# Projecting the second attention's queries and branch three's keys with (dimension, head) on the rows

## The chip, the cores and the metric

The program runs on one core of a Trainium2 chip. The metric is the device time of one execution in microseconds (us), lower is better. The core has TensorE (PE, matrix products, into the eight banks of PSUM), VectorE (DVE), ScalarE (ACT), GpSimd (POOL) and SyncE (SP, which here only issues transfers). Each engine works through its own list of instructions in order, and semaphores tie the lists together.

## What is computed

Thirty-two sequences of 256 tokens and 128 channels go through attention A (16 heads of 8), a feed-forward layer, attention B, and the feed-forward layer again. The change touches attention B alone, and there the queries `q` (for all three branches) and the keys `kw` of branch three:

```python
nq = _rms(x @ w_cq, g_qnorm)                                  # (B, T, 96)
q_nope = (nq @ w_dq_nope).reshape(B, T, N_HEAD, NOPE)          # 16 heads x 32
q_rope = _rope((nq @ w_dq_rope).reshape(B, T, N_HEAD, ROPE_D)) # 16 heads x 64
q = jnp.concatenate([q_nope, q_rope], axis=-1)
kw = (x @ w_wink).reshape(B, T, N_HEAD, NOPE + ROPE_D)
kw = jnp.concatenate([kw[..., :NOPE], _rope(kw[..., NOPE:])], axis=-1)
a1 = _attn(q, k1, v1, causal=True)      # all 256 keys, k1's rope part shared by the heads
a2 = _attn(q, ks, vs, causal=False)     # 32 selected tokens
a3 = _attn(q, kw, vw, causal=True)
out = (g0 * a1 + g1 * a2 + g2 * a3) @ w_proj
```

`_rope` turns the halves (x1, x2) of the 64 rope dimensions into (x1 cos - x2 sin, x1 sin + x2 cos), with angles by token and dimension.

## The kernel before

The sequences are pipelined by hand. A turn of the loop does attention A, the first feed-forward and B's small projections for one sequence, most of attention B for the one before, and the end of B and the second feed-forward for the one before that: 34 turns, of which 32 carry attention B. Within a turn every engine walks one written table, `ORDER` (L66), of steps such as `B_q:3`. A step's parts on PE, DVE, ACT, POOL and SP have the same name, and each engine does those parts that it has. Nothing is reordered while it runs, so the table fixes what is queued behind what. `B_q:3` is the fourth `B_q` step.

PE fills PSUM banks that ACT or DVE empties: two banks `by_act`, two `by_dve`, used in turn, and a step that fills one waits until the step two places before it in that pair has been emptied (`fill`). Two more pairs, `sq` and `sk`, hold scores: `A_max`, `B_max1`, `B_max3` (row maxima, reduced by DVE, L1081) and `A_t`, `B_t1`, `B_t3` (transposed scores, exponentials by ACT, L916). `B_m1` and `B_m3` turn the maxima and send them by a small transfer of SP into a row of `qT`, ahead of `B_t1` and `B_t3`. `B_pv1` and `B_pv3` multiply by the values; DVE takes a reciprocal and a product and adds into `osum`. `B_pv2` adds branch two. `B_out` projects `osum` and so waits for the last of these.

The heads' operands are `qT`, `k1T` and `kwT`: 96 rows (64 rope dimensions, then 32 others), by head and token. `q` and `kw` come like this, for each group `g` of four heads and each half `tb` of the tokens, so in eight `B_q` and eight `B_w` steps:

- PE multiplies with the tokens on the rows: `project_heads` (L606), one matmul of 4 x 96 = 384 columns into a `by_dve` bank.
- DVE multiplies the bank by cosines into `full` (384 wide, L1156) and its rope part, halves swapped, by sines into `swapped` (256 wide, L1159). `full` is a ring of four.
- POOL adds `swapped` into `full` (L1384).
- PE turns the four heads' [128, 96] pieces with the identity (steps `B_qT`, `B_wT`, L611), after waiting for POOL, and ACT copies the bank into `qT` or `kwT` (L891).

For `k1T` the projection with the weights' columns on the rows stands already: `B_kn` (two steps, L697) gives rows of (head, dimension) by token for two groups in one bank, two matmuls of 256 columns, and ACT copies each head's 32 rows by itself (L950, four copies a step). Its rope part is one for all heads: `B_krT` turns it, ACT empties it, and SP copies it to the heads with four transfers of 256 KB (`spread_keys`, L458), for which `B_max1` waits.

Other steps that the prediction names: `B_krope` and `A_norm` open DVE's turn, `B_out` and `F1_norm` follow; a norm sends its variance to POOL for a power (L1362) and waits for it. `A_qkv` and `A_split` make attention A's operands; `A_m` turns its maxima.

Of the kernel before, what the change touches and what calls it, by code (L numbers as in the profile page):

```python
# [56 lines left out]
def steps(text):  # L57
# [10 lines left out]
    B_qT:1 A_split:0 B_keep A_qkv:1 B_max1:0 A_split:1 B_qT:2 A_turn:0 B_v:1 B_rank A_turn:1 F1_h:0 B_max1:1
    A_turn:2 A_turn:3 B_q:4 B_qT:3 A_turn:4 B_max1:2 B_q:5 B_max1:3 A_turn:5 B_pos B_max1:4 A_turn:6 A_turn:7
    B_q:6 F1_h:1 B_sel A_max:0 A_max:1 B_qT:4 B_w:0 F1_h:2 B_qT:5 B_qT:6 A_max:2 A_max:3 B_wT:0 A_max:4 A_max:5  # L70
    A_max:6 A_max:7 B_q:7 A_max:8 B_kn:1 A_max:9 A_max:10 A_max:11 B_vw:1 B_qT:7 A_m B_max1:5 B_max1:6 F1_out
    A_t:0 B_max1:7 A_t:1 B_w:1 A_t:2 B_max1:8 B_max1:9 B_gate A_t:3 A_t:4 B_max1:10 B_wT:1 A_t:5 B_max1:11 B_ks
    B_w:2 B_m1 A_t:6 B_w:3 A_pv:0 B_wT:2 B_w:4 B_max3:0 B_soft B_t1:0 B_t1:1 B_t1:2 B_vs A_t:7 B_ksT A_t:8
    B_wT:3 B_max3:1 A_t:9 B_max3:2 A_t:10 B_w:5 A_t:11 B_max3:3 B_t1:3 B_max3:4 B_pv1:0 A_pv:1 B_t1:4 B_w:6 A_o
    B_t1:5 B_wT:4 B_wT:5 B_w:7 B_t1:6 A_yT B_max3:5 B_pv1:1 B_wT:6 B_wT:7 B_t1:7 B_max3:6 A_out B_t1:8 B_s2T:0
    F0_norm B_pv1:2 B_max3:7 B_s2T:1 B_t1:9 B_max3:8 F0_xT B_t1:10 B_max3:9 B_max3:10 F0_h:0 B_max3:11 F0_h:1
# [1377 lines left out]
```

## Time and profile before

| | us |
|---|---|
| median of 3 runs | 3939.57 (3938.28 to 3942.3) |
| the profiled execution | 3939.4 |
| its span in the profile | 3937.6 |
| PE busy | 3718.3 |
| DVE busy | 2990.3 |
| ACT busy | 1816.0 |
| POOL busy | 697.3 |

### The profile page before, as it was taken

The page shows a single profiled execution, that of the slowest core. Times are in us where ns is not written, and L with a number is a line of the kernel's source. Part 1 is how long each engine was busy: PE and PEld are TensorE (multiplying, and loading weights), DVE is VectorE, ACT ScalarE, POOL GpSimd, SP SyncE. Part 2 cuts the span into 40 slices and gives each one's busy share as a digit, 9 for nine tenths or more (in the row PEclk, how much of TensorE's full clock was granted, in tenths as well). Part 3 has the DMA queues.
Part 4 walks back from the last instruction along what each step waited for, and adds up shares of the span by engine and source line. Part 5 has one row for each costly group of instructions (what it writes and reads, how often), then busy time and mean ns, then how long its engine had stood idle before and what let it go on. Part 6 is the DMA issues. An engine that isn't in the chain of part 4 may idle for free.

```text
span 3937.6 us, 80986 instructions
## 1 busy us (share of the span) xinstructions
PE 3718.3 (94%) x32567; PEld 2672.5 (68%) x32887; DVE 2990.3 (76%) x6833; ACT 1816.0 (46%) x3244; POOL 697.3 (18%) x1288
## 2 busy tenths in 40 slices
...
GB/s 53 13 14 4 15 15 13 14 15 4 15 15 14 14 15 4 15 15 14 14 15 4 15 14 15 13 15 5 15 13 15 14 15 4 15 13 15 13 14 4
DMA packets 71007, 53.28 MB, mean 14 GB/s; under 512 B 17200, under 2 KB 70192, under 8 KB 70640
## 3 DMA queue, kind: packets, MB, share of 16 engines
...
## 4 chain that ended last, share of the span: by engine, by line
PE 85%; DVE 7%; ACT 4%; issue 3%; POOL 1%; DMA 1%; SPq 1%; DVEq 0%; POOLq 0%; ACTq 0%
PE sk L556 20%; PE by_dve L573 9%; PE by_dve L606 9%; PE sq L540 7%; PE sq L543 5%; PE by_act L611 5%; PE by_act L646 4%; PE sk L559 4%; PE by_dve L622 2%; PE by_act L590 2%; PE by_dve L629 2%; PE by_dve L623 2%; ACT k1T L950 2%; PE by_act L771 2%; PE by_act L697 1%
## 5 line engine op out<-in xcount | busy, mean ns | idle before, releaser
L916 ACT ACTIVATE probs<-sk 128x512 f32<-128x512 f32 x1152 | 683.7, 596 | 830.7 <-PE sk L559 697.8
L1384 POOL TENSOR_TENSOR full<-full,swapped 128x256 f32<-128x256 f32 x512 | 373.1, 729 | 1719.9 <-DVE swapped L1159 1715.6
L1081 DVE TENSOR_REDUCE negs_b<-sq 128x2 f32<-128x512 f32 (+1 forms) x768 | 518.9, 686 | 128.5 <-PE sq L543 113.0
L1110 DVE RECIPROCAL rb<-by_dve 128x256 f32<-128x256 f32 x256 | 449.4, 1756 | 99.3 <-PE by_dve L573 96.6
L1156 DVE TENSOR_TENSOR full<-by_dve,cosx 128x384 f32<-128x384 f32 x512 | 284.2, 555 | 214.1 <-PE by_dve L606 89.4
L556 PE MATMUL sk<-qT,k1T 128*128 128x128 f32 (+1 forms) x2048 | 402.9, 330 | 0.0
L556 PE MATMUL sk<-qT,kwT 128*128 128x128 f32 (+1 forms) x2048 | 396.7, 331 | 1.6 <-DMA qT<-shift_b 1.6
L1362 POOL TENSOR_TENSOR rstd<-var,minus_half 128x2 f32<-128x2 f32 (+1 forms) x161 | 123.0, 764 | 1367.7 <-DVE var L1069 907.4
L543 PE MATMUL sq<-mask_q,ident_h 128*128 128x256 bf16 (+1 forms) x1152 | 360.8, 313 | 0.0
L559 PE MATMUL sk<-mask_k,ident_h 128*128 128x256 bf16 (+1 forms) x1152 | 356.7, 310 | 0.0
L556 PEld LDWEIGHTS sk<-qT,k1T 128*128 128x128 f32 x2048 | 311.2, 191 | 49.9 <-issue 19.5
L556 PEld LDWEIGHTS sk<-qT,kwT 128*128 128x128 f32 x2048 | 307.9, 191 | 51.1 <-issue 12.7
L611 PE MATMUL by_act<-ident,full 128*96 128x128 f32 x2048 | 294.1, 274 | 2.7 <-ACT k1T L950 1.6
L1081 DVE TENSOR_REDUCE negs_a<-sq 128x2 f32<-128x512 f32 (+1 forms) x384 | 252.0, 687 | 45.8 <-PE sq L543 42.5
L611 PEld LDWEIGHTS by_act<-ident,full 128*96 128x96 f32 x2048 | 229.2, 126 | 58.5 <-issue 19.7
L606 PE MATMUL by_dve<-wlora,nT 96*128 96x384 f32 x512 | 218.3, 508 | 25.8 <-DVE qk L1195 23.5
L950 ACT ACTIVATE k1T<-by_act 32x512 f32<-32x512 f32 x256 | 150.2, 587 | 158.9 <-PE by_act L697 156.7
L573 PE MATMUL by_dve<-probs,ones 128*32 128x256 f32 (+1 forms) x4096 | 213.3, 326 | 0.0
L1159 DVE TENSOR_TENSOR swapped<-by_dve,sinx 128x256 f32<-128x256 f32 x512 | 212.6, 415 | 0.0
L606 PE MATMUL by_dve<-wwink,xnT_b 128*128 128x384 f32 x512 | 210.7, 493 | 0.0
L891 ACT ACTIVATE kwT<-by_act 96x512 f32<-96x512 f32 x256 | 145.1, 593 | 97.9 <-PE by_act L611 97.1
L891 ACT ACTIVATE qT<-by_act 96x512 f32<-96x512 f32 x256 | 147.9, 590 | 80.8 <-PE by_act L611 75.5
...
## 6 DMA issues: line engine op xcount, KB each, us to landing
k1T<-shift_b SPq DMA_DIRECT2D x128, 256.0 KB, 4.7
x<-L_attn_a_x SPq DMA_DIRECT2D x32, 128.0 KB, 2.1
out<-y SPq DMA_DIRECT2D x32, 128.0 KB, 1.8
...
```

What stands on the lines that cost most here:

```text
L543: pe.matmul(diagonal, ident_h[:, :], mask_q[:, :].unsqueeze(1).broadcast_to((P, len(hs), P)), start=False, stop=True, skip_group_check=Tru ...
L556: pe.matmul(b[:, j * w:(j + 1) * w], use["key"][0:k, h, kb * P:(kb + 1) * P], use["q"][0:k, h, T - w:T], start=(j == 0), stop=False, skip_ ...
L559: pe.matmul(diagonal, ident_h[:, :], mask_k[:, :].unsqueeze(1).broadcast_to((P, len(hs), P)), start=False, stop=True, skip_group_check=Tru ...
L573: mm = pe.matmul(b[VD * j:VD * (j + 1), sums * T + tb * P:(sums + 1) * T], stationary, weights, start=(tb == 0), stop=(tb == 1), skip_grou ...
L606: filled(pe.matmul(b[0:rows, 0:G * DB], lhsT, w[:, G * g:G * g + G, :], start=True, stop=True))
L611: mm = pe.transpose(bank_of(name, n)[0:DB, j * P:(j + 1) * P], src(j), ident[:, :])
L891: act.activation(dst, src(bank_of(name, n)), ACT.Copy).then_inc(s["act_used"], 1)
L916: act.activation(probs[:, slot_of_probs(use["t"], g), t, :], sk[n % 2][:, :], ACT.Exp, scale=use["scale"]).then_inc(s["probs"], 1)
L1081: dve.tensor_reduce(dst[:, int(m % PIECES > 0), first + hs[0]:first + hs[-1] + 1], sq[n % 2][:, :].rearrange("p (j w) -> p j w", w=w), AX_ ...
L1110: then(dve.reciprocal(rd, b[:, T:2 * T]))
L1156: dve.tensor_tensor(dst, v, cosines.unsqueeze(1).broadcast_to((P, G, DB)), ALU.mult)
L1384: pool.tensor_tensor(dst, dst, swapped[:, begun("roped", (name, n)) % 2, :, :], ALU.add)\
```

## The change

The rope parts are projected with (dimension, head) on the rows and the tokens along the free axis. For a group of four heads one matmul gives the first halves (32 dimensions x 4 heads = 128 rows, 256 tokens) and one the second halves, both into one `by_dve` bank: `project_group`, steps `B_q:0` to `B_q:3` and `B_w:0` to `B_w:3`. DVE makes two products of the whole bank, 512 wide, with tables that hold sin, cos and -sin for each row and token (`turns`), POOL adds them, and SP sends the two halves with two transfers of 128 KB to the heads' rows of `qT` or `kwT` (`heads_in`). The other 32 dimensions come as in `B_kn`: steps `B_qn:0`, `B_qn:1`, `B_wn:0`, `B_wn:1`, two matmuls of 256 columns, four copies by ACT. `B_qT` and `B_wT` are gone. The ring `full` has two places (8 KB a row in all, 6 KB before); DVE waits for the landing of the step two before it in the ring. PE waits for the landings at the first `B_max1`, `B_max3` and `B_s2T` of a group. The weights are laid out for this on the host. `mean_of` is dropped for `ones`, with 1/T in the exponential's scale, and `ov` shares the memory of `qk`. `ORDER` is another table; two lines of it stand here.

```diff
-    B_krope B_v:0 B_q:0 B_kn:0 A_norm B_out B_qT:0 B_krT B_q:1 A_xT F1_norm A_qkv:0 B_q:2 B_vw:0 B_q:3 F1_xT
+    B_krope A_norm B_qn:0 B_out B_q:0 F1_norm B_krT A_xT B_v:0 B_vw:0 A_qkv:0 B_q:1 B_kn:0 A_split:0 A_qkv:1
...
-RING = 4
+RING = 2
...
+                def heads_in(name, g, dst, sem):
+
+                    sp.wait_ge(*at(i, "roped", done("roped", name, g)))
+                    for half in range(2):
+                        sp.dma_start(dst[NOPE * half:NOPE * (half + 1), G * g:G * g + G, :],
+                                     full[:, ring_of(name, g), half, 0, :]).then_inc(s[f"{sem}{g}"], 16)
...
-                def project_heads(name, n, g, lhsT, w, rows, needs=None):
-                    b = fill(name, n, needs)
-                    filled(pe.matmul(b[0:rows, 0:G * DB], lhsT, w[:, G * g:G * g + G, :], start=True, stop=True))
...
-                def turn_roped(name, n, source):
-                    fill(name, n)
-                    pe.wait_ge(*at(i, "roped", done("roped", source, n)))
-                    turn_heads(name, n, lambda j: full[:, ring_of(source, n), j, :])
+                def project_group(name, g, w, xT, needs):
+
+                    b = fill(name, g, needs)
+                    for part in range(2):
+                        mm = pe.matmul(b[:, part * T:(part + 1) * T], w[:, g, part, :], xT, start=True, stop=True)
+                    filled(mm)
+
+                def project_nope(name, n, w, xT, needs):
+
+                    b = fill(name, n, needs)
+                    for g in range(2 * n, 2 * n + 2):
+                        mm = pe.matmul(b[:, g % 2 * T:(g % 2 + 1) * T], w[:, g, 2, :], xT, start=True, stop=True)
+                    filled(mm)
...
-                        taken("B_wT", 2 * (m // PIECES) + 1)
+                        g = m // PIECES
+                        pe.wait_ge(*at(i, f"w_in{g}", 32))
+                        taken("B_wn", g // 2)
...
-                        taken(*max([("B_qT", 2 * g + 1), ("B_kn", g // 2)], key=ORDER.index))
+                        pe.wait_ge(*at(i, f"q_in{g}", 32))
+                        taken(*max([("B_qn", g // 2), ("B_kn", g // 2)], key=ORDER.index))
...
+                def turn_group(name, g):
+                    before_it = RING_STEPS.index((name, g)) - RING
+                    if before_it >= 0:
+                        other, m = RING_STEPS[before_it]
+                        dve.wait_ge(*at(i, f"{'q' if other == 'B_q' else 'w'}_in{m}", 32))
+                    b = full_bank(name, g)[:, :].rearrange("p (k t) -> p k t", k=2)
+                    products = full[:, ring_of(name, g), :, :, :]
+                    dve.tensor_tensor(products[:, 0, :, :], b, turns[:, 1:3, :], ALU.mult)
+                    empties(dve.tensor_tensor(products[:, 1, :, :], b, turns[:, 0:2, :], ALU.mult))
...
+                def add_products(name, g):
+
+                    pool.wait_ge(*at(i, *emptied(name, g)))
+                    products = full[:, ring_of(name, g), :, :, :]
+                    pool.tensor_tensor(products[:, :, 0, :], products[:, :, 0, :], products[:, :, 1, :], ALU.add)\
+                        .then_inc(s["roped"], 1)
```

**PE, the seam between two turns.** Before, from `B_nT` to the next turn's `B_krT`; L704 is `B_v`, L606 `B_q`, L697 `B_kn`, L836 `B_out`, L611 `B_qT`:

```order
L528 MATMUL by_act<-ident,nrm 128x128 x2
L800 MATMUL by_dve<-p2T,vsel 128x256 x2
L679 MATMUL by_act<-xnT_b,wimp_all 128x256
L704 MATMUL by_act<-wkv_all,nT 128x512
L606 MATMUL by_dve<-wlora,nT 128x384
L697 MATMUL by_act<-nT,wkv_all 128x256 x2
L836 MATMUL by_dve<-wproj,osum 128x128 x8
L611 MATMUL by_act<-ident,full 96x128 x4
L523 LDWEIGHTS ident_h
L713 MATMUL by_act<-ident,kr 64x128 x2
```

After, from `B_nT` on; L580 is `B_pv3:3`, L685 `B_imp`, L811 `B_pv2:1`, L622 `B_qn:0`, L850 `B_out`, L615 `B_q:0`:

```order
L535 MATMUL by_act<-ident,nrm 128x128 x2
L580 MATMUL by_dve<-probs,vw 32x256 x4
L580 MATMUL by_dve<-probs,vw 32x128 x4
L580 MATMUL by_dve<-probs,ones 32x256 x4
L580 MATMUL by_dve<-probs,ones 32x128 x4
L685 MATMUL by_act<-xnT_b,wimp_all 128x256
L811 MATMUL by_dve<-p2T,vsel 128x256 x2
L622 MATMUL by_act<-nT,wlora 128x256 x2
L850 MATMUL by_dve<-wproj,osum 128x128 x8
L615 MATMUL by_dve<-nT,wlora 128x256 x2
L530 LDWEIGHTS ident_h
L720 MATMUL by_act<-ident,kr 64x128 x2
```

`B_pv3:3` has moved behind `B_nT`, and only `B_qn:0` stands between `B_pv2:1` and `B_out`, where `B_v:0`, `B_q:0` and `B_kn:0` stood (and `B_imp`).

**SP, one turn.** Before, from the k1T copies on (L447 stores y, L435 loads x, L452 sends the shifts):

```order
L458 DMA k1T<-shift_b 64x4x256 x4
L447 DMA out<-y 128x2x128
L452 DMA qT<-shift_b 1x16x256
L435 DMA x<-L_attn_a_x 128x2x128
L452 DMA qT<-shift_b 1x16x256
```

After, from the turn's first transfer on:

```order
L463 DMA qT<-full 32x4x256 [waits s_roped]
L463 DMA qT<-full 32x4x256
L456 DMA k1T<-shift_b 64x4x256 [waits s_act_used]
L456 DMA k1T<-shift_b 64x4x256 x3
L463 DMA qT<-full 32x4x256 [waits s_roped]
L463 DMA qT<-full 32x4x256
L463 DMA qT<-full 32x4x256 [waits s_roped]
L463 DMA qT<-full 32x4x256
L463 DMA kwT<-full 32x4x256 [waits s_roped]
L463 DMA kwT<-full 32x4x256
```

Sixteen transfers a turn have come in, and the first pair, with its wait for POOL, stands ahead of the k1T copies.

**PE, behind A_m.** Before, from `F1_out` (L629) on: L556 with qTa is `A_t`, L540 `B_max1`, L606 `B_w:1`:

```order
L629 MATMUL by_dve<-wdown,hT 128x128 x6
L556 MATMUL sk<-qTa,kTa 128x128 x4
L559 MATMUL sk<-mask_k,ident_h 128x512
L540 MATMUL sq<-k1T,qT 128x256 x2
L543 MATMUL sq<-mask_q,ident_h 128x2x128
L556 MATMUL sk<-qTa,kTa 128x256 x2
L559 MATMUL sk<-mask_k,ident_h 128x2x128
L606 MATMUL by_dve<-wwink,xnT_b 128x384
L556 MATMUL sk<-qTa,kTa 128x256 x2
L559 MATMUL sk<-mask_k,ident_h 128x2x128
```

After, from `F1_out` (L635) on:

```order
L635 MATMUL by_dve<-wdown,hT 128x128 x6
L563 MATMUL sk<-qTa,kTa 128x128 x4
L566 MATMUL sk<-mask_k,ident_h 128x512
L547 MATMUL sq<-k1T,qT 128x256 x2
L550 MATMUL sq<-mask_q,ident_h 128x2x128
L563 MATMUL sk<-qTa,kTa 128x256 x2
L566 MATMUL sk<-mask_k,ident_h 128x2x128
L547 MATMUL sq<-k1T,qT 128x256 x2
L550 MATMUL sq<-mask_q,ident_h 128x2x128
L563 MATMUL sk<-qTa,kTa 128x256 x2
L566 MATMUL sk<-mask_k,ident_h 128x2x128
```

`B_w:1` has left the place between two `A_t`, and a `B_max1`, which DVE must reduce, stands there.

## Rows read from the trace of the kernel before

**Rows 1.** The page's first part: busy us (share of the span) and instructions of each engine

```profile
PE 3718.3 (94%) x32567; PEld 2672.5 (68%) x32887; DVE 2990.3 (76%) x6833; ACT 1816.0 (46%) x3244; POOL 697.3 (18%) x1288
```

**Rows 2.** Source view of L679: count, ns min/median/max, first and last start us, form

```profile
L679 PE MATMUL by_act<-xnT_b,wimp_all x64: 379/379/635, 146.5 to 3820.0; 128*128 128x256 f32 x64
```

**Rows 3.** Windows of one turn: PE, PEld, DVE, ACT, POOL busy; clock, DMA share, GB/s

```profile
2164.00:2205.00 41.00, 38.28 (x242) 24.69 (x252) 34.31 (x91) 21.72 (x36) 13.53 (x29) 1.00 0.14 27
2205.00:2282.35 77.35, 76.65 (x776) 58.23 (x775) 58.09 (x123) 34.73 (x66) 8.23 (x11) 1.00 0.02 6
```

**Rows 4.** Timeline of PE at a turn's start: start us, us, engine, line

```profile
2161.85 0.44 PE L528 MATMUL by_act<-ident,nrm 128*128 128x128 f32 x2
...
2164.06 1.13 PE L704 MATMUL by_act<-wkv_all,nT 128*128 128x512 f32 x2 [0.47 <-ACT imp L891]
2165.02 0.81 PE L606 MATMUL by_dve<-wlora,nT 96*128 96x384 f32 x2
2165.67 1.03 PE L697 MATMUL by_act<-nT,wkv_all 128*128 128x256 f32 x4
2166.53 1.95 PE L836 MATMUL by_dve<-wproj,osum 128*128 128x128 f32 x16
...
2174.15 0.91 PE L606 MATMUL by_dve<-wlora,nT 96*128 96x384 f32 x2 [0.78 <-DVE qk L1195]
...
2175.12 0.60 PE L611 MATMUL by_act<-ident,full 128*96 128x128 f32 x4
2175.56 0.81 PE L635 MATMUL by_dve<-wqkv,xnT 128*128 128x384 f32 x2
2176.49 0.39 PE L540 MATMUL sq<-k1T,qT 96*128 96x128 bf16 x4
```

**Rows 5.** Groups by line and shape, PE: xcount, busy us, mean ns, idle before

```profile
L611 PE MATMUL by_act<-ident,full 128*96 128x128 f32 x2048 | 294.1, 274 | 2.7 <-ACT k1T L950 1.6 <-POOL full L1384 0.9 <-ACT qT L891 0.2
...
L606 PE MATMUL by_dve<-wlora,nT 96*128 96x384 f32 x512 | 218.3, 508 | 25.8 <-DVE qk L1195 23.5 <-DVE hT L1177 1.4 <-ACT vw L891 0.7
...
L697 PE MATMUL by_act<-nT,wkv_all 128*128 128x256 f32 x256 | 66.7, 383 | 0.0
```

**Rows 6.** Timeline of DVE, the same turn

```profile
2164.83 0.69 DVE L1132 TENSOR_TENSOR osum<-by_dve,osum 128x512 f32<-128x512 f32 x1
2165.44 0.28 DVE L1266 TENSOR_TENSOR kr<-small,cosx 128x128 f32<-128x128 f32 x1
...
2166.96 0.48 DVE L1063 BATCH_NORM_STATS2 stats<-x 128x6 f32<-128x128 f32 x2
...
2169.26 0.42 DVE L1182 TENSOR_TENSOR x<-by_dve,x_old 128x256 f32<-128x256 f32 x1
...
2185.71 0.55 DVE L1156 TENSOR_TENSOR full<-by_dve,cosx 128x384 f32<-128x384 f32 x1
2186.17 0.42 DVE L1159 TENSOR_TENSOR swapped<-by_dve,sinx 128x256 f32<-128x256 f32 x1
2186.50 0.68 DVE L1081 TENSOR_REDUCE negs_b<-sq 128x2 f32<-128x512 f32 x1
...
2207.59 1.29 DVE L1081 TENSOR_REDUCE negs_b<-sq 128x2 f32<-128x512 f32 x2
```

**Rows 7.** Groups by line and shape, POOL and ACT

```profile
L1384 POOL TENSOR_TENSOR full<-full,swapped 128x256 f32<-128x256 f32 x512 | 373.1, 729 | 1719.9 <-DVE swapped L1159 1715.6
...
L950 ACT ACTIVATE k1T<-by_act 32x512 f32<-32x512 f32 x256 | 150.2, 587 | 158.9 <-PE by_act L697 156.7
...
L1373 POOL TENSOR_TENSOR rest_k<-qk,kstack 128x128 f32<-128x128 f32 x64 | 32.1, 501 | 5.2
```

**Rows 8.** SP's timeline; landings of L458's copies, 2160 to 2290; issues (KB, us to landing)

```profile
2170.05 3.75 SPq L458 DMA_DIRECT2D k1T<-shift_b  x4
...
DMA to landing us min/median/max: 3.3/4.1/5.8
...
x<-L_attn_a_x SPq DMA_DIRECT2D x32, 128.0 KB, 2.1
```

More of the change, by code:

```diff
@@ L66 @@
 ORDER = steps("""
-    B_krope B_v:0 B_q:0 B_kn:0 A_norm B_out B_qT:0 B_krT B_q:1 A_xT F1_norm A_qkv:0 B_q:2 B_vw:0 B_q:3 F1_xT
[L68 to L76, printed above, removed]
@@ L77 @@
-    B_t1:11 F0_h:2 B_m3 B_s2:0 B_s2:1 B_pv1:3 F0_out B_t3:0 B_t3:1 B_t3:2 B_t3:3 B_norm B_n2:0 B_n2:1 B_t3:4
-    B_t3:5 B_t3:6 B_pv3:0 B_t3:7 B_xT B_pv3:1 B_t3:8 B_p2:0 B_pv3:2 B_p2:1 B_small B_t3:9 B_t3:10 B_rms B_t3:11
-    B_pv2:0 B_pv3:3 B_nT B_pv2:1 B_imp
+    B_krope A_norm B_qn:0 B_out B_q:0 F1_norm B_krT A_xT B_v:0 B_vw:0 A_qkv:0 B_q:1 B_kn:0 A_split:0 A_qkv:1
+    B_max1:0 A_split:1 F1_xT A_turn:0 B_max1:1 F1_h:0 A_turn:1 B_v:1 B_max1:2 B_rank F1_h:1 A_turn:2 A_turn:3
+    B_max1:3 A_turn:4 A_turn:5 A_turn:6 B_q:2 A_turn:7 A_max:0 A_max:1 B_w:0 B_qn:1 A_max:2 A_max:3 B_pos B_kn:1
@@ new lines @@
+    A_max:4 A_max:5 B_q:3 A_max:6 B_sel B_keep A_max:7 F1_h:2 B_vw:1 A_max:8 B_wn:0 A_max:9 A_max:10 A_max:11
+    B_max1:4 B_wn:1 A_m B_max1:5 B_max1:6 F1_out A_t:0 B_max1:7 A_t:1 B_max1:8 A_t:2 B_gate A_t:3 B_max1:9 A_t:4
+    B_max1:10 A_t:5 B_max1:11 B_ks A_t:6 B_m1 B_max3:0 B_vs B_w:1 A_pv:0 B_soft B_max3:1 A_t:7 B_t1:0 B_w:2
+    B_t1:1 B_w:3 A_t:8 A_t:9 B_max3:2 B_ksT B_t1:2 B_max3:3 A_t:10 B_max3:4 A_t:11 B_max3:5 B_t1:3 B_pv1:0
+    B_max3:6 A_pv:1 B_t1:4 B_t1:5 A_o B_t1:6 B_pv1:1 A_yT B_t1:7 A_out B_t1:8 F0_norm B_t1:9 B_max3:7 B_pv1:2
@@ L80 @@
+    B_s2T:0 F0_xT B_max3:8 B_max3:9 B_s2T:1 F0_h:0 F0_h:1 B_max3:10 B_t1:10 B_max3:11 F0_h:2 B_t1:11 B_m3 B_s2:0
+    B_s2:1 B_pv1:3 F0_out B_t3:0 B_n2:0 B_n2:1 B_norm B_t3:1 B_t3:2 B_t3:3 B_t3:4 B_t3:5 B_t3:6 B_pv3:0 B_p2:0
+    B_xT B_pv3:1 B_t3:7 B_p2:1 B_small B_t3:8 B_rms B_t3:9 B_pv2:0 B_t3:10 B_pv3:2 B_t3:11 B_nT B_pv3:3 B_imp
+    B_pv2:1
 """)
@@ L85 @@
 SLOTS = 3
-_ACT = "A_xT A_turn A_pv A_yT F0_xT B_xT B_small B_imp B_nT B_m1 B_m3 B_kn B_v B_krT B_qT B_vw B_wT B_sel B_ksT B_s2T B_p2 F1_xT"
+_ACT = "A_xT A_turn A_pv A_yT F0_xT B_xT B_small B_imp B_nT B_m1 B_m3 B_kn B_v B_krT B_qn B_vw B_wn B_sel B_ksT B_s2T B_p2 F1_xT"
 _DVE = "A_qkv A_m A_out F0_h F0_out B_gate B_q B_w B_pos B_ks B_vs B_out F1_h F1_out " \
@@ L104 @@
     "tanh": {"F0_h": 1, "F1_h": 1},
+    **{f"q_in{g}": {"B_q": 8} for g in range(NG)}, **{f"w_in{g}": {"B_w": 8} for g in range(NG)},
     "roped": dict(B_q=1, B_w=1, B_ks=1), "krope": {"B_krope": 1},
@@ L211, in build @@
         ones = sb("ones", [P, P])
-        mean_of = sb("mean_of", [P, P])
         slots = sb("slots", [P, KEEP])
-        cosx = sb("cosx", [P, TB, DB])
+        cosx = sb("cosx", [P, TB, ROPE])
         sinx = sb("sinx", [P, TB, ROPE])
+        turns = sb("turns", [P, 3, T])
         cosk = sb("cosk", [P, DB])
@@ L765, in b_s2T @@
                 def b_s2T(u):
+                    for g in (2 * u, 2 * u + 1):
+                        pe.wait_ge(*at(i, f"q_in{g}", 32))
+                    taken("B_qn", u)
                     b = fill("B_s2T", u, needs=emptied("B_ksT") if u == 0 else None)
```

122 lines of the change are left out of this document (58 added, 64 removed).

## The prediction

> **What bounds the kernel now.** I read the page's first part first [rows 1]: TensorE (PE) is busy for 94% of the span, VectorE (DVE) for 76%, ScalarE (ACT) for 46%, GpSimd (POOL) for 18%. That says that PE is the bound, but not where. B_imp's matmul stands once in a turn, from 146.5 to 3820.0 us [rows 2]: 118.5 us for each of 31 turns between, and 32 turns carry the second attention. The windows of one turn show two halves [rows 3]. From the turn's start to A_m (41 us) PE is busy 38.28 us and DVE 34.31 us, and PE's timeline has waits, 0.47 us for ACT's imp and 0.78 us for DVE's qk among them [rows 4]. I call it the handshake stretch. From A_m to the turn's end PE is busy 76.65 of 77.35 us and DVE 58.09: the dense stretch. What leaves PE in the dense stretch shortens the turn one for one; in the handshake stretch it does so only where PE is what the others wait for.
>
> **PE's work.** Removed: eight B_q and eight B_w steps (one matmul of 384 columns each) and sixteen steps of four transposes. Added: twelve steps of two matmuls of 256 columns each (four B_q, four B_w, two B_qn, two B_wn); B_kn is just such a step now. I take start to start where no wait stands between [rows 4]: a 384-column step 0.65 us (2165.02 to 2165.67), four transposes 0.44 us (2175.12 to 2175.56), B_kn 0.86 us (2165.67 to 2166.53). So 16 x 0.65 + 16 x 0.44 = 17.44 us against 12 x 0.86 = 10.32 us: 7.1 us less a turn. The columns projected are the same, 6144; what goes is the transposing. In the dense stretch seven B_w and seven B_wT go and three B_w come: 7 x 1.09 - 3 x 0.86 = 5.05 us less.
>
> The groups by line show more [rows 5]: 294.1 us for the transposes, 218.3 us for B_q and, taken alike, as much for B_w; and 66.7 us for B_kn's 64 steps, so 400 us for twelve such steps in 32 turns. That way 294 + 437 - 400 = 331 us would go, against 7.1 x 32 = 227. But matmuls overlap in these rows: the four transposes that last 0.60 us are followed by the next matmul after 0.44 [rows 4]. The Trainium skill says the same of this view (Perfetto Trace Analysis, Identifying the Most-Contended Engine): matmul busy time is a poor measure because matmuls are pipelined. By busy rows the time would be 3939.4 - 331 = 3608 us; by starts, which I take, PE's part is 227 us.
>
> **DVE, POOL, ACT.** A rope step now is two products, 384 and 256 wide, 0.46 + 0.33 us from start to start (2185.71, 2186.17, 2186.50) [rows 6]; the new one is two products 512 wide from PSUM. The nearest row is B_pv2's sum of by_dve and osum, 512 wide: 0.69 us long and 0.61 to the next start [rows 6]. So 1.22 us a step, and 16 x 0.79 = 12.6 us become 8 x 1.22 = 9.8 us: 2.9 us less DVE a turn, 1.9 of it in the dense stretch, where it hides. POOL adds 512 elements at once instead of 256: 729 ns for 256 and 501 ns for 128 [rows 7] give 1.19 us on a straight line (bounds 0.73 and 1.46). ACT makes sixteen copies a turn before and after, of like size, 0.59 us each for k1T's [rows 7]: nothing. Ones instead of mean_of, with 1/T in the exponential: nothing, the same instructions. The setup loads one table more (384 KB) and two strided pieces less: within 3 us either way, behind the other loads.
>
> **What is new on the path: SP and the landings.** The heads' rows now come by DMA, two of 128 KB a group, issued by SP behind POOL's sum. SP's queue is in order, and at the turn's start B_q:0's pair stands ahead of the four k1T copies that B_max1 also needs. I count from T = 2161.85, where B_nT begins and B_pv3:3 has ended [rows 4]. In the new order B_pv3:3 ends at T, then come B_imp (0.43), B_pv2:1 (0.86) and B_qn:0 (0.86), so PE is at B_out at T+2.2. B_out needs B_pv2:1 emptied, which DVE did until 2165.44, T+3.6 [rows 6]; B_v, B_q and B_kn were its cover, and now PE waits 1.4 us. B_out takes 1.8 (its row lasts 1.95), B_q:0 0.86: T+6.3. DVE: B_krope 0.7, A_norm 2.3 (2166.96 to 2169.26), x3's sum 0.4, B_q:0 1.2: T+8.3. POOL 1.2: T+9.5; F1_norm's power now stands behind that sum and is wanted at about the same moment. SP: two issues at 0.5 (a k1T copy, twice as large, takes 0.94: 3.75 for four) [rows 8]: T+10.5. The first k1T copy lands after 3.3 to 5.8 us, median 4.1 [rows 8]: T+13.8 to T+16.3, taken T+14.6. The q pair itself (2.1 us for the 128 KB of x [rows 8]) is in by then. In the kernel before the copies were issued at 2170.05, T+8.2, and B_max1:0 began at 2176.49, T+14.6. So all that PE sheds ahead of B_max1:0 is spent on this chain.
>
> The Trainium skill (DMA: Bandwidth & Descriptors, Anatomy of one DMA) gives a transfer some 2.0 us of fixed cost, mostly the write receipt. It speaks against the change, since a step of transposes had none of it. By its formula, an estimate made for the other way of issuing, 256 KB would take 2.6 us; the 2.1 us row agrees in size, and the sum stays as it is.
>
> From B_max1:0 to A_m PE loses five 384-column steps and seven of transposes (6.3 us) and gets six of 0.86 and F1_xT (5.4 us): 0.9 less. DVE's rope there goes from 4.0 to 3.7 us. For seven steps fewer that wait for POOL or a bank I allow 0.6 us of gaps. **Handshake stretch: 0.9 + 0.6 = 1.5 us** (bounds 0 and 6: nothing, or nearly all that the busiest engine leaves of 41).
>
> The later groups are not late. Between B_q:2 and the B_max1:6 that needs it lie twelve A_max. B_m1's small transfer stands behind B_q:3's pair and ahead of B_w:1's, both far. The ring of two makes DVE wait at B_w:3 for B_w:1's landing, with A_pv:0, B_max3:1, A_t:7, B_t1:0, B_w:2 and B_t1:1 between, about 6 us, against 1.2 + 1.2 + 1.0 + 2.1 = 5.5 for the chain; if it is late, B_max3's maxima and B_pv1:0's reciprocal queue behind it on DVE. From A_m to B_m1 DVE has A_m's 2.6 us (2205 to 2207.59), seven maxima at 0.61, gate and y: 7.9 us [rows 6]; PE, without B_w:1, B_wT:1 and B_w:2, has about 7. I take 0.4 us for these covers (bounds 0 and 1.5). **Dense stretch: 5.05 - 0.4 = 4.65 us.**
>
> **Sum.** 1.5 + 4.65 = 6.15 us a turn, x 32 = 197 us. The profiled execution took 3939.4 us, 1.8 more than its span, and the median of the three runs is 3939.57: 3939.6 - 197 = 3742.6 us.
>
> **Rivals.** (a) More converts: the new order closes the gaps too, and the handshake stretch falls to its busiest engine, DVE's 34.3 - 1.0 = 33.3, and 2 us of gaps, 5.7 less instead of 1.5. Then 10.35 x 32 = 331 us, 3608, where the busy rows' time lies too; from 8 us a turn on (3684) I count it here. For it: neither engine is full in that stretch [rows 3]. Against: the chain to B_max1:0. (b) Waits take the cover's place: the handshake stretch gives nothing and the dense one 3.5 of 5.05, because DVE paces A_m to B_m1 and B_w:3 waits for its ring: 3.5 x 32 = 112, 3828. For it: the 7.9 against 7 above. Against: DVE has 19 us free in the dense stretch. (c) Slower: the first k1T copy lands late behind the q pair. It decides once B_max1:0 slips by more than 6.15 us, a landing over 10.2 us after its issue instead of 4.1; at 12 us it costs 7.9, so 1.75 x 32 = 56 over, 3996. Against: the longest landing seen is 5.8. (d) The change sheds no transposing in effect, as a 256-column pair costs what a 384-column step and its transposes did: 12 x 1.09 = 13.1, and 4.4 less at most in a turn, 3799 or more. B_kn's starts speak against it; it falls in (b).
>
> **Chances.** Forecast, 3684 to 3790: 0.56. (a) 0.14. (b), 3790 to 3931: 0.20. Within 0.2%, 8 us, which is about what a measurement of this kernel can tell from no change: 0.03. (c) 0.07. So faster 0.90, same 0.03, slower 0.07. The range leaves out the far part of (a), the upper part of (b), and (c): 3655 to 3830.
>
> **What would show it.** Right: no transposes out of full; PE still over 98% busy in a dense stretch of some 72.7 us; the k1T copies issued near T+10.5 and B_max1:0 near T+14.6; products of 0.69 us on DVE; POOL's sum near 1.2 us. Wrong: PE waiting for landings of qT or kwT in the dense stretch; products over 0.9 us; POOL's sum over 1.5 us; a handshake stretch under 37 us or over 42.

## The result, and the profile after

The changed kernel takes 3847.61 us (median of 4 runs, 3841.63 to 3853.19) against 3939.1 us before: ratio 0.9766, 95% interval 0.9749 to 0.9783. It is 91.5 us faster. 3742.6 us had been predicted, so less than half of the expected 197 us came. The profiled execution's span is 3846.4 us.

The page's first part, of the kernel after; it answers to [rows 1]:

```profile
PE 3537.6 (92%) x31031; PEld 2575.3 (67%) x31351; DVE 2926.3 (76%) x6320; ACT 1846.6 (48%) x3244; POOL 639.0 (17%) x1032
```

PE's busy time fell by 181 us and the span by 91. So half of what PE's rows lost turned into time in which PE isn't busy. Source view of B_imp's line; it answers to [rows 2]:

```profile
L685 PE MATMUL by_act<-xnT_b,wimp_all x64: 379/483/631, 145.5 to 3727.2; 128*128 128x256 f32 x64
```

A turn is (3727.2 - 145.5) / 31 = 115.5 us, where it was 118.5: 3.0 us less instead of 6.15. PE's timeline of one turn, from B_imp to A_m, shows where it is lost; it answers to [rows 4] and runs to the first instruction of A_m:

```profile
1994.99 0.70 PE L685 MATMUL by_act<-xnT_b,wimp_all 128*128 128x256 f32 x2
1995.53 1.03 PE L811 MATMUL by_dve<-p2T,vsel 128*128 128x256 f32 x4
...
1998.71 2.05 PE L850 MATMUL by_dve<-wproj,osum 128*128 128x128 f32 x16 [1.30 <-DVE osum L1140]
...
2009.72 0.41 PE L547 MATMUL sq<-k1T,qT 96*128 96x128 bf16 x4 [2.02 <-DMA k1T<-shift_b]
...
2022.35 0.40 PE L547 MATMUL sq<-kTa,qTa 48*128 48x128 bf16 x4 [1.11 <-ACT kTa L905]
...
2038.40 0.42 PE L535 MATMUL by_dve<-ident,negs_a 128*96 128x128 f32 x2 [0.32 <-DVE negs_a L1099]
```

Three waits of over 1 us stand here, at B_out, at B_max1:0 and at A_max:0: 4.4 us, where before no wait of that stretch was over 0.78. B_imp to A_m takes 43.41 us. Before, B_nT and B_pv2:1 (1.14 us) stood between the end of B_pv3:3, the prediction's T, and B_imp; counted from T, the stretch took 43.57. It saves 0.16 us, not 1.5. Even that is no saving: B_nT's 0.27 us, from 2161.85 to 2162.12, now stand ahead of B_pv3:3, in the dense stretch. The same work took 43.30 us and takes 43.41.

The turn above is one of the shorter ones. In the trace 26 of the 31 stretches from B_imp to A_m are about 1.5 us longer, 44.9 us. The windows of such a turn (PE, PEld, DVE, ACT, POOL busy; clock, DMA share, GB/s) show why; they answer to [rows 3]:

```profile
1879.00:1893.80 14.80, 11.62 (x66) 7.81 (x59) 12.11 (x32) 6.99 (x13) 4.03 (x5) 1.00 0.19 44
1893.80:1895.50 1.70, 1.21 (x15) 1.06 (x16) 1.60 (x6) 0.33 (x1) 1.54 (x6) 1.00 0.97 195
1895.50:1898.95 3.45, 3.45 (x17) 2.61 (x17) 2.67 (x7) 1.45 (x3) 3.13 (x12) 0.51 0.85 173
1898.95:1922.00 23.05, 21.53 (x144) 14.05 (x150) 17.69 (x38) 15.19 (x23) 4.26 (x5) 1.00 0.12 36
1922.00:1994.00 72.00, 70.97 (x721) 53.90 (x726) 55.83 (x116) 33.44 (x63) 6.93 (x7) 1.00 0.05 16
```

The third window has PE's granted clock at 0.51, that is at 1.2 GHz instead of 2.4. It begins 1.2 us after the wait at B_max1:0 has ended (PE starts again at 1894.29). PE is busy all through it, with work that at full clock takes half as long. The same gate projection (F1_h), at half clock and a moment later at full:

```profile
1896.28 1.06 PE L628 MATMUL by_dve<-xnT_f,wgate 128*128 128x256 f32 x2
...
1900.35 0.59 PE L628 MATMUL by_dve<-xnT_f,wgate 128*128 128x256 f32 x2
```

The kernel before had half clock in one of its 31 stretches, the first; its mean granted clock was 0.992, and this one's is 0.982. The last window is the dense stretch, where PE is busy for 70.97 of 72 us.

What the prediction had said of DVE, POOL and SP can be read from their timelines, in the turn of 1994.99:

```profile
2002.06 0.69 DVE L1175 TENSOR_TENSOR full<-by_dve,turns 128x512 f32<-128x512 f32 x1
2002.66 0.68 DVE L1176 TENSOR_TENSOR full<-by_dve,turns 128x512 f32<-128x512 f32 x1
2003.42 1.26 POOL L1398 TENSOR_TENSOR full<-full 128x512 f32<-128x512 f32 x1 [2.37 <-DVE full L1176]
2004.71 1.20 SPq L463 DMA_DIRECT2D qT<-full  x2
2005.96 3.50 SPq L456 DMA_DIRECT2D k1T<-shift_b  x4
...
2006.71 2.38 ACT L959 ACTIVATE k1T<-by_act 32x512 f32<-32x512 f32 x4 [1.78 <-PE by_act L704]
```

From T = 1994.99 the queries are on SP at T+9.7, the keys' copies at T+11.0, and B_max1:0 begins at T+14.7.

The list of waits (engine, tile and line waited with, releaser: us in total, times, longest):

```profile
PE sq L547 <- DMA k1T<-shift_b: 67.8, 32, 4.2
PE by_dve L850 <- DVE osum L1140: 42.8, 32, 2.6
DVE full L1175 <- DMA kwT<-full: 38.5, 32, 1.8
PE sq L547 <- ACT kTa L905: 35.5, 32, 1.1
```

A turn's saving is thus made of three parts. From A_m to B_imp an undisturbed turn took 75.88 us before, 74.74 without the 1.14 us of B_nT and B_pv2:1, and now takes 70.47: 4.27 us less, 4.18 in the mean over 31 turns. From B_imp to A_m 0.18 us are saved where the clock is full (shortest against shortest, 43.57 and 43.39), and 1.40 us lost again in the mean by the half clock. 4.18 + 0.18 - 1.40 = 2.96 us. With B_nT's 0.27 us counted in the dense stretch before as well as after, the parts are 4.45, -0.09 and -1.40.

### The profile page after: what moved, and what is told of

It is laid out like the page before. It is cut to its first block, busy times and chain, and to the rows that moved or that the text cites. A ratio compares the mean times of both kernels' runs of the same rounds, so it can differ in the third digit from the quotient of the medians.

```text
span 3846.4 us, 77111 instructions
## 1 busy us (share of the span) xinstructions
PE 3537.6 (92%) x31031; PEld 2575.3 (67%) x31351; DVE 2926.3 (76%) x6320; ACT 1846.6 (48%) x3244; POOL 639.0 (17%) x1032
## 4 chain that ended last, share of the span: by engine, by line
PE 77%; DVE 9%; DMA 4%; ACT 4%; issue 2%; POOL 2%; SPq 1%; DVEq 0%; POOLq 0%; ACTq 0%
PE sk L563 20%; PE by_dve L580 9%; PE sq L547 8%; PE sq L550 5%; PE by_dve L615 5%; PE sk L566 4%; DMA k1T<-shift_b 3%; PE by_act L652 3%; PE by_dve L628 3%; PE by_act L597 2%; PE by_dve L629 2%; ACT kTa L905 2%; PE by_dve L635 2%; PE by_act L622 2%; PE by_act L782 2%
## 5 line engine op out<-in xcount | busy, mean ns | idle before, releaser
L1398 POOL TENSOR_TENSOR full<-full 128x512 f32<-128x512 f32 x256 | 325.2, 1271 | 873.0 <-DVE full L1176 873.0
L1175 DVE TENSOR_TENSOR full<-by_dve,turns 128x512 f32<-128x512 f32 x256 | 176.7, 690 | 90.4 <-PE by_dve L615 49.9
L959 ACT ACTIVATE qT<-by_act 32x512 f32<-32x512 f32 x256 | 150.5, 588 | 153.7 <-PE by_act L622 151.5
L547 PE MATMUL sq<-k1T,qT 96*128 96x128 bf16 (+1 forms) x1024 | 156.4, 256 | 68.6 <-DMA k1T<-shift_b 67.8
L580 PE MATMUL by_dve<-probs,ones 128*32 128x256 f32 (+1 forms) x4096 | 213.4, 326 | 0.0
L547 PE MATMUL sq<-kTa,qTa 48*128 48x128 bf16 (+1 forms) x1024 | 152.7, 250 | 43.3 <-ACT kTa L905 35.5
L959 ACT ACTIVATE k1T<-by_act 32x512 f32<-32x512 f32 x256 | 150.4, 588 | 69.4 <-PE by_act L704 67.1
L959 ACT ACTIVATE kwT<-by_act 32x512 f32<-32x512 f32 x256 | 150.5, 588 | 59.3 <-PE by_act L622 57.0
L1176 DVE TENSOR_TENSOR full<-by_dve,turns 128x512 f32<-128x512 f32 x256 | 174.2, 681 | 0.0
L547 PEld LDWEIGHTS sq<-k1T,qT 96*128 96x128 bf16 x1024 | 76.8, 99 | 135.0 <-DMA k1T<-shift_b 87.2
L550 PEld LDWEIGHTS sq<-mask_q,ident_h 128*128 128x128 bf16 x1152 | 111.7, 97 | 80.4 <-issue 56.5
```

Of the source, the lines that this page charges most:

```text
L547: pe.matmul(b[:, j * w:(j + 1) * w], view(use["q"][0:k, h, qb * P:(qb + 1) * P]), view(use["key"][0:k, h, 0:w]), start=(j == 0), stop=Fals ...
L550: pe.matmul(diagonal, ident_h[:, :], mask_q[:, :].unsqueeze(1).broadcast_to((P, len(hs), P)), start=False, stop=True, skip_group_check=Tru ...
L580: mm = pe.matmul(b[VD * j:VD * (j + 1), sums * T + tb * P:(sums + 1) * T], stationary, weights, start=(tb == 0), stop=(tb == 1), skip_grou ...
L959: ins = act.activation(dst[ROPE:DB, 2 * G * n + j:2 * G * (n + 1):G, :], bank_of(name, n)[NOPE * j:NOPE * (j + 1), :] .rearrange("p (g t) ...
L1175: dve.tensor_tensor(products[:, 0, :, :], b, turns[:, 1:3, :], ALU.mult)
L1398: pool.tensor_tensor(products[:, :, 0, :], products[:, :, 0, :], products[:, :, 1, :], ALU.add)\
```

## The experiments

Two things had to be explained: why the stretch from B_imp to A_m gave nothing, and what the half clock cost and came from. The three waits above were suspects for both. In the table the ratio is to the kernel before, timed beside each; "shortest" is the shortest stretch from B_imp to A_m in the trace, thus one at full clock; "mean" is over 31 turns; "long" counts the turns with 0.9 us or more over the shortest. The 1.14 us are B_nT and B_pv2:1; the one long turn of the kernel before and of e10 is the first.

| kernel | us | ratio to before (95%) | shortest | mean | long |
|---|---|---|---|---|---|
| before | 3939.1 | 1 | 42.43 + 1.14 | 42.55 + 1.14 | 1 |
| changed | 3847.6 | 0.9766 (0.9749-0.9783) | 43.39 | 44.91 | 26 |
| e1: B_q:0 early | 3861.0 | 0.9799 (0.9785-0.9814) | 44.21 | 45.46 | 21 |
| e2: A_turn:7 before B_q:2 | 3798.1 | 0.9644 (0.9630-0.9659) | 42.65 | 43.33 | 12 |
| e3: a key copy first | 3839.8 | 0.9748 (0.9730-0.9766) | 43.34 | 44.59 | 23 |
| e4: idle matmuls in both waits | 3813.3 | 0.9676 (0.9660-0.9692) | 43.36 | 43.78 | 7 |
| e6: 12 transposes back | 3873.5 | 0.9835 (0.9821-0.9850) | 43.35 | 44.40 | 17 |
| e7: more VectorE | 3848.6 | 0.9765 (0.9750-0.9779) | 43.37 | 45.07 | 27 |
| e8: e2, and B_max1:0 later | 3826.6 | 0.9714 (0.9698-0.9730) | 43.09 | 44.10 | 19 |
| e10: e2 + e4 | 3780.7 | 0.9597 (0.9583-0.9611) | 42.65 | 42.83 | 1 |
| e12: e2, new order | 3949.6 | 1.0013 (0.9991-1.0036) | 43.97 | 48.25 | 27 |
| e13: e12 + e4 | 3826.2 | 0.9711 (0.9697-0.9726) | 43.88 | 44.08 | 2 |
| e14: idle matmuls at B_out | 3851.3 | 0.9777 (0.9763-0.9792) | 43.37 | 45.20 | 28 |
| e15: idle matmuls at B_max1:0 | 3812.9 | 0.9676 (0.9660-0.9693) | 43.36 | 43.78 | 6 |

### Does A_max:0's wait explain the stretch? (e2, e7)

```diff
-    ... B_q:2 A_turn:7 A_max:0 ...
+    ... A_turn:7 B_q:2 A_max:0 ...
```

> The changed kernel with B_q:2 moved from ahead of A_turn:7 to behind it, so that it stands between A_turn:7 and A_max:0 while ACT copies kTa. PE waits 1.1 us there now, and VectorE 1.0. Theory 'cover': 0.86 us of the wait goes, 0.8 x 32 = 26 us, 3822. If the rest of the stretch (ACT's copies or VectorE's maxima) sets the pace: 3848.

The wait on ScalarE's kTa copy is all but gone (1.1 us in all, where 35.5 stood), the shortest stretch fell from 43.39 to 42.65 us, and 49.5 us were saved. 0.74 us x 32 = 24 us is the wait itself. The rest came because the stretches at half clock got fewer, 12 long turns instead of 26. Why they did isn't shown: the wait at B_max1:0, 11 us ahead of the place that was changed, is as long as before (2.00 us a turn, 67.1 in all against 67.8). One projection, moved by one place in the order, is worth more than half of what the whole change brought.

> The changed kernel with two more reductions of 512 elements on VectorE (0.6 us each to the next start), ahead of B_max1:1's maxima, the result unused. Theory 'VectorE': its list sets the stretch from the turn's start to A_m: 1.2 x 32 = 38 us more, 3886. If PE or the landings set it: 3848 to 3855.

With two wide reductions (0.68 us each; their result isn't read) put on VectorE ahead of the maxima of B_max1:1, neither the time nor the stretch changed. VectorE is not what sets that place.

### Is the keys' landing what B_max1:0 waits for? (e1, e3, e8)

```diff
-    B_krope A_norm B_qn:0 B_out B_q:0 F1_norm ...
+    B_krope B_q:0 A_norm B_qn:0 B_out F1_norm ...
```

> The changed kernel (3847.6 us) with B_q:0 moved to stand right behind B_krope, ahead of A_norm, B_qn:0 and B_out, on all engines. The pair for the query rows and the k1T copies are then issued some 3 us earlier in a turn. Theory 'landing': the wait at B_max1:0 (2.0 us) and most of that at B_out (1.3 us) go and every us of them shortens the turn: 2.5 x 32 = 80 us, 3768, and with the half-clock windows gone too (1.4 x 32 = 45) 3723. Theory 'VectorE': its list has no idle time from B_krope to B_rank, so PE's waits only move; what goes is the half-clock windows, if they follow from these waits: 3800. If the windows don't follow from them either: 3845.

All the outcomes named missed: it is 13 us slower than the changed kernel. The list of waits of e1:

```profile
PE by_act L535 <- DVE xn L1080: 82.1, 32, 34.8
PE sq L547 <- ACT k1T L959: 62.2, 32, 2.6
PE by_dve L615 <- DVE osum L1125: 45.2, 31, 1.5
```

The wait for the landing is gone. In its place B_max1:0 waits for ScalarE's copies of B_kn:0 (62.2 us in all, where 67.8 had been for the landing). B_q:0 itself waits for the bank of B_pv3:3, and A_xT for a norm that now comes behind VectorE's products of B_q:0 (1.46 us each in the turn whose B_max1:0 begins at 1901.05; 34.8 of the 82.1 us are one wait at the program's start, which the changed kernel has too). For e3 SP issues the keys' copy for the first heads ahead of the pair:

```diff
+def queries_in(g):
+    if g == 0:
+        sp.wait_ge(*at(i, *emptied("B_krT")))
+        sp.dma_start(k1T[0:ROPE, 0:G, :], ...).then_inc(s["k_spread0"], 16)
+    heads_in("B_q", g, qT, "q_in")
```

> The changed kernel, with one issue of SP moved: the first of the four copies of the turned keys (k1T of heads 0 to 2) goes ahead of the pair of transfers that brings queries' group 0 to qT. In the changed kernel the first matmul of B_max1:0 waits 2.02 us and is released by that copy's landing, 5.0 us after SP began the pair ahead of it (1.20 us). Theory L (that landing alone sets it): the copy is issued 1.2 us earlier, so the wait falls to about 0.8 us, some 1.2 us a turn, 38 us in all, 3810 us; with fewer stretches at half clock perhaps 3790. Rival Q (others stand close behind): ScalarE ends its B_kn:0 copies into k1T only 0.6 us before the released matmul, and the pair for qT is now issued some 0.9 us later with a landing of 3.0 us, so it lands about where the copy landed; the wait stays at 1.8 to 2.0 us, only its releaser is another (qT or ScalarE), and the time stays within 0.3% of 3848 us.

The rival held for the time, not for the length of the wait. The wait list of e3 (its lines are six higher):

```profile
PE sq L553 <- ACT k1T L965: 48.2, 31, 1.9
```

The wait fell from about 2.0 to 1.5 us, and the shortest stretch by only 0.05: in the turn whose B_max1:0 begins at 1994.64, B_max1:1 follows it after 1.76 us, where it was 1.33 (2009.72 to 2011.05), and A_turn:0 between them now waits for VectorE's qstack. ScalarE's copies of B_kn:0 end 0.6 us ahead of the landing (in the rows above 2006.71 + 2.38 = 2009.1 against 2009.72) and are next in line. e8 goes the other way and lays work into the wait:

```diff
-    B_max1:0 A_split:1 F1_xT A_turn:0 B_max1:1
+    A_split:1 F1_xT A_turn:0 B_max1:0 B_max1:1      (with e2's edit)
```

> The changed kernel with two edits of the order: A_turn:7 stands ahead of B_q:2 again (so the projection covers ScalarE's copy that A_max:0 waits for, 3798 us alone), and B_max1:0 stands behind A_split:1, F1_xT and A_turn:0 instead of ahead of them. Those take TensorE 0.2 + 0.65 us that it can do while the first copy of the keys is under way. Theory L (the wait at B_max1:0 is for the landing, a fixed time): the 2.0 us wait shrinks by what is moved ahead, 0.9 us a turn, and the undisturbed stretch from B_imp to A_m goes from 42.7 to 41.8 us: 3798 - 28 = 3770 us, and some 15 to 30 us less again if the shorter wait leaves fewer stretches at half clock (13 in that kernel). Rival C (the wait only moves: A_turn:0 waits for VectorE's rope on queries, or B_max1:1 is then held by VectorE's maxima of B_max1:0, which begin later): the stretch stays at 42.7 and the time at 3790 to 3805 us.

The wait only moved, as rival C had it, and it grew: the stretch is 0.44 us longer than in e2, and the time lies above the rival's range too. In the list of e8, A_turn:0 waits for VectorE's qstack:

```profile
PE by_act L652 <- DVE qstack L1212: 75.1, 32, 2.4
```

So three chains end within about 1 us at this place: in the turn of e2 whose B_max1:0 begins at 1981.72, released by the landing, ScalarE's k1T copies end at 1981.1 and VectorE's qstack at 1982.2. No single one sets it.

### What the transposes cost (e6)

```diff
+if name == "B_w" and g and part == 0:
+    for j in range(4):
+        pe.transpose(b[:, j * P:(j + 1) * P], x0_like[:, :], ident[:, :])
```

> The changed kernel, with four of the removed 128x128 float32 transposes put back as idle work in each of B_w:1, B_w:2 and B_w:3 (their result is overwritten by the projection behind them): 12 transposes a turn, in the stretch that runs from A_m to B_imp, where TensorE has next to no idle time. It measures what such a group costs there. By the difference of start times ahead of the prediction a group took 0.44 us of TensorE's time: 3 x 0.44 = 1.3 us a turn, 42 us in all, so about 3890 us, and the stretch goes from 70.5 to 71.8 us. By the busy time of the groups, which counts a matmul's pipelined end too (0.58 us each), it would be 55 us, 3903 us. Rival: the stretch has slack beside VectorE and ScalarE, and takes less than 0.6 us a turn, under 20 us in all.

The stretch from A_m to B_imp went from 70.47 to 71.73 us: 1.26 us for three groups, 0.42 each, as start to start had given (0.44). The busy row gives more:

```profile
L619 PE MATMUL by_dve<-ident,before_k 128*128 128x128 f32 x384 | 59.4, 277 | 0.0
```

That is 4 x 59.4 / 384 = 0.62 us a group, half as much again as it costs. The Trainium skill (Perfetto Trace Analysis, Identifying the Most-Contended Engine) holds matmul busy time for a poor measure of how near a kernel is to its limit, since pipelined instructions look smaller in the trace. That it is a poor measure agrees with this trace, but here it is off the other way: the busy rows, 0.62 us, are larger than the cost, 0.42. The time rose by only 26 us, not 40, because 17 turns were long instead of 26; why there were fewer stays open.

### Does the clock cost what it seems to, and which wait goes before it? (e4, e14, e15)

Idle matmuls, whose result the next fill overwrites, keep PE busy where it waited: five 512 columns wide at B_out, eight ahead of B_max1:0. They shorten no wait; they stand in it.

```diff
 if m == 0:
+    for _ in range(8):
+        pe.matmul(sq[n % 2][...], ident_h[:, :], mask_k[...].broadcast_to((P, 4, P)), ...)
 pe.wait_ge(*at(i, f"k_spread{g}", 16))
```

> The changed kernel with PE doing useless bf16 matmuls (512 columns, 0.22 us each) where it waits: eight ahead of B_max1:0's wait for the k1T copy, five ahead of B_out's wait for VectorE. They write into the bank that the step overwrites. No wait is shorter. Theory 'clock': the half-clock windows of 3.4 us, one in most turns, follow from these waits and cost 1.4 us a turn: none left, 45 us less, 3803. If the windows have another cause, or PE at half clock hides behind VectorE: 3848, or up to 10 us more from the filler.

> The changed kernel, with idle matmuls only in TensorE's wait of 1.3 us at B_out, none in the one of 2.0 us at B_max1:0. It tells which wait goes before the stretches at half clock. Theory B (it takes both waits within 11 us of each other): most of the 27 stretches go, 3815 us. Theory C (the longer wait alone sets them): 20 or more stay, 3835 to 3850 us. The undisturbed stretch from B_imp to A_m stays at 43.4 us.

> The changed kernel, with idle matmuls only in TensorE's wait of 2.0 us at B_max1:0, none at B_out. Theory B (it takes both waits): most of the 27 stretches at half clock go, about 3815 us. Theory C (the longer wait alone sets them): the same here, 3815 us, but with the kernel that fills only B_out unchanged. If instead that one gains and this one doesn't, it is the wait at B_out.

e4's shortest stretch is that of the changed kernel (43.36 and 43.39 us), yet 7 turns are long instead of 26, and 34 us are saved with no wait taken away. So 34 of the 47 us that the long turns cost ((44.91 - 43.39) x 31) are shown to be the half clock's price. e15 gives the same 35 us with idle matmuls at B_max1:0 alone, and e14, at B_out alone, gives nothing (28 long turns). So it is the 2.0 us wait for the keys that goes before the half clock; the 1.3 us wait, 11 us earlier, does nothing of that kind. The mean clocks of e14 and of e15:

```profile
core 0: 3856.0 us, clock 0.980
core 0: 3809.5 us, clock 0.993
```

The Trainium skill (TensorE: Matmul & The Clock Gate, HAM oscillation — how this bites in real kernels) tells of a kernel that waited for a transfer in each tile and ran slow behind each wait, and prices it at the throttled time times (1 - 1.2/2.4). For the 29 stretches of 3.4 us that the clock's records show in the turns of the changed kernel that gives 49 us, and 47 us were measured: the trace agrees.

### Both together, and an order that looked better (e10, e12, e13)

> The changed kernel with both single edits that helped: A_turn:7 ahead of B_q:2, and idle matmuls (whose result nobody reads) in TensorE's waits at B_out and B_max1:0, so that it isn't idle there. If wait and clock are separate causes, the undisturbed stretch from B_imp to A_m is 42.66 us (the order's share, 0.8 us a turn) and nearly no stretch at half clock is left (6 in the kernel with idle matmuls alone): 113.13 us a turn in nearly all turns, that is 3847.6 - 31 x (115.5 - 113.2) = 3776 us, range 3768 to 3790. If the order's gain was itself through the clock only, or the idle matmuls delay B_max1:0 once the wait in front of it changes, it stays at 3795 to 3815.

This is the fastest kernel: 3780.71 us, 66.9 less than the changed one and 158 less than before. The shortest stretch is e2's 42.65, and one turn in 31 is long. The gains of e2 and e4, 49.5 and 34.3 us, don't add up to it, since e2's holds some of the half clock's price already; the wait's own 24 us and the 47 us of the long turns do, within 4 us. Its waits, and its clock:

```profile
PE by_dve L856 <- DVE osum L1136: 15.7, 31, 0.5
...
PE sq L547 <- DMA k1T<-shift_b: 12.6, 32, 2.3
```

```profile
core 0: 3780.2 us, clock 0.991
```

e12 was meant to lay real work into the wait in place of idle matmuls:

```diff
-    B_krT A_xT B_v:0 B_vw:0 A_qkv:0 B_q:1 B_kn:0 A_split:0 A_qkv:1
-    B_max1:0 A_split:1 F1_xT A_turn:0 B_max1:1
+    B_krT A_xT B_kn:0 A_qkv:0 A_qkv:1 B_v:0 B_vw:0 A_split:0 A_split:1 B_q:1
+    F1_xT A_turn:0 B_max1:0 B_max1:1                (with e2's edit)
```

> The changed kernel with A_turn:7 ahead of B_q:2 (3798 us alone; its stretch from B_imp to A_m is 42.66 us undisturbed), and the order between B_krT and B_max1 written anew: B_kn:0, A_qkv:0, A_qkv:1 come first, then B_v:0, B_vw:0 and B_q:1, then F1_xT and A_turn:0 ahead of B_max1:0. When only the last of these was done, A_turn:0 waited 2.39 us for qstack, since VectorE had B_q:1's rope ahead of the split; now the split stands first on VectorE. Theory M (enough work is ready to lie in the landing's time): B_max1:0's wait falls by about A_turn:0's 0.65 + F1_xT's 0.22 us, to 1.1 us, and the stretch to 41.8 us; 31 x 0.87 = 27 us less, 3771 us, and less again if the half-clock stretches get fewer. Rival N (VectorE and ScalarE aren't ready with anything, whatever stands first): a wait of 1.5 to 2.5 us stays in front of A_turn:0 or B_max1:0, the stretch stays at 42.4 to 43.2 us, the time at 3790 to 3820 us.

> The same order, with idle matmuls at B_out and ahead of B_max1:0 so that TensorE isn't idle there. With theory M it is the shortest of all: 41.8 + 70.5 = 112.3 us in nearly every turn, 3755 us. With rival N it comes out at 3775 to 3795 us, as the kernel with A_turn:7 moved and idle matmuls did (3781), or above it where eight idle matmuls (about 1.7 us) last longer than what is left of the wait.

Neither theory had it: all that the change had saved is gone (3919.66 to 3960.44 us in ten runs). The landing at B_max1:0 is covered now, but the wait has moved to B_max1:3, which needs the queries' group 1. Its timeline rows, of PE and then of DVE, POOL and SP:

```profile
1824.56 0.40 PE L547 MATMUL sq<-k1T,qT 96*128 96x128 bf16 x4 [0.18 <-DMA k1T<-shift_b]
...
1832.67 0.39 PE L547 MATMUL sq<-k1T,qT 96*128 96x128 bf16 x4 [2.17 <-issue]
```

```profile
1825.64 0.68 DVE L1176 TENSOR_TENSOR full<-by_dve,turns 128x512 f32<-128x512 f32 x1
...
1827.14 0.42 POOL L1384 TENSOR_TENSOR kstack<-rest_k,kstack 128x128 bf16<-128x128 f32 x1
1827.64 1.27 POOL L1398 TENSOR_TENSOR full<-full 128x512 f32<-128x512 f32 x1
1828.94 1.24 SPq L463 DMA_DIRECT2D qT<-full  x2
```

The profile names no releaser ("issue"). The pair is issued at 1828.94, its last part lands at 1832.58 by the trace's landings, all the keys' copies have landed by 1829.32, and PE goes on at 1832.67. So it waits for the queries' pair. POOL begins their sum 1.3 us after VectorE's products, since attention A's kstack now stands ahead of it. Behind the wait, windows of the same turn:

```profile
1820.00:1835.00 15.00, 11.29 (x85) 7.86 (x90) 13.09 (x35) 8.75 (x14) 7.02 (x20) 1.00 0.47 107
1835.00:1859.00 24.00, 24.00 (x82) 14.20 (x84) 10.71 (x19) 8.41 (x14) 3.79 (x3) 0.50 0.10 33
1859.00:1864.20 5.20, 4.66 (x26) 2.43 (x25) 3.55 (x7) 3.19 (x6) 0.00 (x0) 1.00 0.00 0
```

24 us at half clock in one piece, here; in most turns 10 to 14 us, once 27.3. The mean stretch is 48.25 us against 43.97 for the shortest: 4.3 x 31 = 133 us. e13 has the same order with idle matmuls at B_out and B_max1:0; the stretches at half clock are gone (clock 0.995) and with them 123 us. The matmuls don't stand at B_max1:3, but as they hold B_max1:0 back they take over two thirds of the wait behind it (e12's list, then e13's):

```profile
PE sq L547 <- issue: 69.9, 32, 3.0
PE sq L547 <- issue: 25.7, 32, 1.8
```

So what was idle time of PE in e12 is spent on matmuls in e13. e13's shortest stretch, 43.88 us, still is 1.2 longer than e10's, so the order was a bad one by its waits too; but the larger part of the harm is the clock's.

## Why the prediction was right or wrong

**The work: right.** No transposes out of full are left. The products take 0.69 and 0.68 us (0.69 predicted), POOL's sum 1.27 us in the mean (1.19 predicted, upper bound 1.46). That transposes cost by start to start, not by busy rows, e6 shows. Rival (a) is out: it needed 5.7 us less in the handshake stretch, where 0.18 came. Rival (d) is out too, since a step of two matmuls of 256 columns took the 0.86 us that the sum had, not 1.09:

```profile
2004.79 1.03 PE L615 MATMUL by_dve<-nT,wlora 96*128 96x256 f32 x4
2005.65 1.03 PE L704 MATMUL by_act<-nT,wkv_all 128*128 128x256 f32 x4
```

**The dense stretch: right within 0.5 us.** 4.18 us a turn in the mean (4.27 undisturbed) against 4.65, with bounds of 3.55 and 5.05; PE is busy for 98.6% of the one shown. The wait of DVE for its ring at B_w:3, written down as a risk, did come: 38.5 us over 32 turns, 1.2 us each; a landing took 3.0 us, where 2.1 had been taken. PE was hardly held by it. Of the 0.47 us that are missing, 0.27 are B_nT's, which moved into this stretch and stood in no term. PE also waits longer there for ScalarE's exponentials, 15.2 us in all, most of it at B_pv3:3, where 8.0 had stood:

```profile
PE by_dve L580 <- ACT probs L925: 15.2, 32, 0.7
```

The sign "PE waits for landings of qT or kwT in the dense stretch" did not appear.

**The path to B_max1:0: right.** B_out's wait was put at 1.4 us and is 1.30; B_max1:0 at T+14.6 and is T+14.7. The copies were issued at T+11.0, not T+10.5: SP's two issues take 1.20 us, not 1.0, and all before them runs a little late. Rival (c) is out, since the slowest landing of a keys' copy was 7.0 us and it needed over 10.2. The 2.6 us for 256 KB, which the prediction worked out by the Trainium skill's formula (DMA: Bandwidth & Descriptors, Anatomy of one DMA) for the other way of issuing and left out of its sum, are well below the 4.7 us median of the keys' copies. What was read too quickly is what stands in the fifteen microseconds: the path had PE stand idle for 1.4 us at B_out and then until the landing at B_max1:0 (1.30 and 2.02 us measured), and both were counted at their length only.

**The handshake stretch: wrong, 0.18 instead of 1.5 us.** The 0.9 us of work between B_max1:0 and A_m did go. The further "0.6 us of gaps", allowed because seven steps fewer wait for POOL or a bank, had the wrong sign. Before, B_q:6, F1_h:1 and B_sel stood between the last A_turn and A_max:0 and covered ScalarE's kTa copy; in the new order A_max:0 follows A_turn:7 at once, and waits 1.11 us. e2 puts one step of cover back: from B_max1:0 to A_m it then takes 27.97 us, against 28.94 before. That is 0.97 us less, the 0.9 of work and almost none of the gaps. This was to be read from the order of the changed kernel. I had walked it to B_max1:0 and no further.

**What no term held: 1.40 us a turn for the half clock.** The sum took PE's clock as full, since before it was; e15, where the mean stretch falls by 1.13 us with nothing changed but matmuls in the wait for the keys, shows that most of it is the price of that wait. Of the 3.19 us a turn that are missing, 1.40 are the clock, 1.32 the handshake stretch and 0.47 the dense one. 31 x 3.19 = 99 of the 105 us by which the forecast was off; the rest lies in the last turn and the two ends.

Rival (b), at 3828 us, came nearest in time, but through the wrong half: it had "the handshake stretch gives nothing", which is so, and 3.5 us in the dense one, where 4.2 came.
